# Memory scan, last two chunks: a new vector's three parts side by side in the score matmuls

### Which function is being tuned?

```
def step(carry, xs):                       # 96 time steps, one after the other
    cp, cm = carry                         # parameters and their momentum, per batch element
    k_t, v_t, q_t, a_t, th_t, e_t = xs
    g = vmap(grad(loss))(cp, k_t, v_t)     # loss: mean((silu(k W0 + k P0)(W1 + P1) - v)^2)
    nm = m * e_t - th_t * g
    np_ = p * (1 - a_t) + nm
    return (np_, nm), mlp(np_, q_t)
```

### Which lines change?

Parts of the new vector side by side.

In chunks 4 and 5 the score matmuls of `forward_scores` become three for each weight block: part w of the old vectors meets parts 0 to 2-w of the new one in one matmul of 24, 16 or 8 columns. The results lie in three sets of columns in PSUM (`score_h3`, 240 columns). DVE adds them with one `reduce_sum` into a new SBUF tile `score_sum` and waits for that; `weigh` then reads the scores there, not in PSUM. `score_y`, `first_y` and `first_h` move to other columns of the same PSUM bank. Chunks 0 to 3 keep the six matmuls.

```diff
+        score_sum, score_summed = sb("score_sum", [128, 2, NCH - 1, 2 * QB]), sem("score_summed")
...
+        score_h3 = lambda g: ps[:, g, 0:3 * (NCH - 1) * 2 * QB].rearrange("p (m c j) -> p m c j", m=3, c=NCH - 1)
-        score_y = lambda g: ps[:, g, 128:128 + (NCH - 1) * 2 * QB]...
-        first_y = lambda g: ps[:, g, 256:256 + QB]
-        first_h = lambda g: ps[:, g, 320:320 + 4 * QB]
+        score_y = lambda g: ps[:, g, 256:256 + (NCH - 1) * 2 * QB]...
+        first_y = lambda g: ps[:, g, 352:352 + QB]
+        first_h = lambda g: ps[:, g, 384:384 + 4 * QB]
...
-                            for cc in range(c):
+                            for cc in range(c if c >= APART else 0):
+                                for b2 in range(2):
+                                    for a in range(2):
+                                        for w in range(3):
+                                            MM(score_h3(g)[:, 0:3 - w, cc, b2 * QB:(b2 + 1) * QB], h_f[:, cc, w, a, (2 * b2 + g) * GW:(2 * b2 + g + 1) * GW],
+                                               h_now[:, g, 0:3 - w, (2 * a + b2) * QB:(2 * a + b2 + 1) * QB], start=a + w == 0, stop=True, skip_group_check=True)
+                            for cc in range(c if c < APART else 0):
...
-                            weigh(s, coef_y, score_h, g, k, (scaled, minus_v, this_chunk))
+                            if c >= APART:
+                                V.reduce_sum(score_sum[:, g, 0:c, :], score_h3(g)[:, :, 0:c, :].rearrange("p m c j -> p c j m"), AX.X).then_inc(score_summed, 1)
+                                dve.wait_ge(score_summed, 2 * (t - APART * NC) + g + 1)
+                            weigh(s, coef_y, (lambda g: score_sum[:, g, :, :]) if c >= APART else score_h, g, k, (scaled, minus_v, this_chunk))
```

More of the change, by code:

```diff
@@ L1398, in memory_scan @@
         score_h = lambda g: ps[:, g, 0:(NCH - 1) * 2 * QB].rearrange("p (c j) -> p c j", c=NCH - 1)
-        score_y = lambda g: ps[:, g, 128:128 + (NCH - 1) * 2 * QB].rearrange("p (c j) -> p c j", c=NCH - 1)
-        first_y = lambda g: ps[:, g, 256:256 + QB]
-        first_h = lambda g: ps[:, g, 320:320 + 4 * QB]
+        score_h3 = lambda g: ps[:, g, 0:3 * (NCH - 1) * 2 * QB].rearrange("p (m c j) -> p m c j", m=3, c=NCH - 1)
+        score_y = lambda g: ps[:, g, 256:256 + (NCH - 1) * 2 * QB].rearrange("p (c j) -> p c j", c=NCH - 1)
+        first_y = lambda g: ps[:, g, 352:352 + QB]
+        first_h = lambda g: ps[:, g, 384:384 + 4 * QB]
         hh = lambda g: ps[:, 2 + g, 0:GW]
```

### What does the profiler show before the change?

How to read it: one execution, slowest core, us unless ns; L and a number is a source line. 1 busy time by engine, 2 the same in 40 slices (tenths; PEclk the granted TensorE clock), 3 DMA queues, 4 the chain that set the end, 5 groups by cost and what they waited for, 6 DMA issues and landing times. The chain is left out here.

```text
span 4830.5 us, 123138 instructions
## 1 busy us (share of the span) xinstructions
PE 4060.1 (84%) x50796; PEld 3447.1 (71%) x50796; DVE 2715.6 (56%) x9674; ACT 500.8 (10%) x981; POOL 657.0 (14%) x1709
## 2 busy tenths in 40 slices
PE   7999999999999997876575767879889879987687
PEld 5888887778888975444255666778888879876544
DVE  4544444154444532237568888887887776771412
ACT  0101001301001022112110000000000000001111
POOL 1000000000000000000023232231222221222121
PEclk9999999999999998777555555555555555556678
DMA  1000000000000000000030100000000000003111
GB/s 34 15 15 2 15 15 2 2 14 6 15 1 15 1 2 9 15 4 0 19 81 26 32 24 29 23 23 27 23 26 20 17 26 17 20 16 91 24 35 27
DMA packets 189743, 97.03 MB, mean 20 GB/s; under 512 B 139462, under 2 KB 172534, under 8 KB 188631
## 3 DMA queue, kind: packets, MB, share of 16 engines
q1 hardware_dynamic: 183574, 84.19, 7.4%
q10 hardware_dynamic: 4626, 7.39, 0.4%
q0 software_dynamic: 1280, 2.10, 0.2%
HBM read 76.11 MB, written 15.96 MB: 19 GB/s over the span
## 5 line engine op out<-in xcount | busy, mean ns | idle before, releaser
L1603 PE MATMUL sc_ps<-H,sc_cols 128*128 128x128 f32 x1536 | 394.3, 438 | 0.0
L1594 PE MATMUL sc_ps<-sc_h_now,sc_h_f 128*128 128x8 bf16 x11520 | 332.0, 168 | 73.7 <-DVE sc_h_now L1718 73.2
L1594 PEld LDWEIGHTS sc_ps<-sc_h_now,sc_h_f 128*128 128x128 bf16 x11520 | 319.9, 104 | 80.9 <-DVE sc_h_now L1718 80.0
L340 PEld LDWEIGHTS im_acc<-im_cwt,im_chan 128*128 128x128 f32 x2048 | 268.7, 191 | 123.0 <-issue 123.0
L427 DVE COPY im_chan<-im_ring 128x512 f32<-128x512 f32 x256 | 173.5, 688 | 306.6 <-PE im_ring L296 306.6
L1603 PEld LDWEIGHTS sc_ps<-H,sc_cols 128*128 128x128 f32 x1536 | 342.3, 328 | 0.0
L448 ACT ACTIVATE im_a<-im_acc 128x512 f32<-128x512 f32 x256 | 152.8, 597 | 1440.7 <-PE im_acc L340 1440.7
L338 PE MATMUL im_acc<-im_u,im_e 97*128 97x512 f32 x512 | 265.3, 599 | 37.4 <-DVE im_chan L427 37.4
L340 PE MATMUL im_acc<-im_cwt,im_chan 128*128 x2048 | 270.1, 274 | 0.0
L203 POOL DMA_DIRECT2D image_rows<-im_ho x16 | 9.5, 601 | 1823.2 <-DVEq L439 1823.2
L423 DVE COPY im_u<-im_ring 80x512 f32<-80x512 f32 x256 | 176.0, 687 | 144.8 <-PE im_ring L290 144.8
(11 more groups left out here) (394 smaller groups left out, 7585.4 us busy)
## 6 DMA issues: line engine op xcount, KB each, us to landing
sc_g_row<-mem_g_rows_dram SPq DMA_DIRECT2D x96, 256.0 KB, 3.5
im_wbd<-in_c_mix_dram SPq DMA_DIRECT2D x32, 400.0 KB, 5.8
sc_w_row<-mem_w_rows_dram SPq DMA_DIRECT2D x192, 64.0 KB, 2.5
sw_g_all<-sw_gates SPq DMA_DIRECT2D x8, 768.0 KB
mem_hist_h_dram<-sc_hist_h ACTq DMA_DIRECT2D x6, 512.0 KB, 3.1
mem_hist_dz_dram<-sc_hist_dz ACTq DMA_DIRECT2D x6, 512.0 KB, 3.9
mo_hist_dz<-mem_hist_dz_dram SPq DMA_DIRECT2D x8, 384.0 KB, 6.3
mo_hist_h<-mem_hist_h_dram SPq DMA_DIRECT2D x8, 384.0 KB, 6.5
```

What stands on the lines that cost most here:

```text
L340: mm = MM(acc[:, p % 2, m:512:4], chan[:, p % 2, m * 128:(m + 1) * 128], cwt[:, bass.ds(l, 1), :].rearrange("p a c -> p (a c)"), start=Fal ...
L1594: MM(score_h(g)[:, cc, b2 * QB:(b2 + 1) * QB], h_f[:, cc, w, a, (2 * b2 + g) * GW:(2 * b2 + g + 1) * GW], now(a, b2, m), start=n == 0, sto ...
L1603: mm = MM(hh(g), cols[:, b2, :], prod[:, g, a, b2 * GW:(b2 + 1) * GW], start=a + b2 == 0, stop=a + b2 == 2)
```

### How fast was the old version?

| | us |
|---|---|
| median of 3 runs | 4805.38 |
| lowest, highest | 4797.8, 4815.11 |
| the profiled execution: time | 4832.4 |
| its span, first to last instruction | 4830.5 |
| stretch of chunk 4 (3617 to 3929 us) | 312 |
| stretch of chunk 5 (3978 to 4341 us) | 363 |

### What was predicted before the run?

A step was taken as one chain hopping between PE and DVE, neither free to run ahead. Group 1's 46 us, minus 9 at group 0, plus 2 in first steps: 39 us off 4805 gives 4766 us, range 4744 to 4792.

### What happened to the run time?

Change in run time: -0.91%.

The changed kernel takes 4764.17 us (median of 5 runs, 4757.27 to 4773.8), against 4805.38 before (5 runs, 4797.8 to 4816.34). The ratio is 0.9909, with a 95% interval from 0.9888 to 0.993: about 41 us less, where 39 were forecast. The profiled execution spans 4762.2 us. Chunks 4 and 5 themselves differ by some 45 us between the two profiles.

What follows compares the result with a forecast made beforehand.

Steps and rivals of the forecast that it cites:

- FS's price: One group's score matmuls: 3.36 to 1.76 us in chunk 5, 2.72 to 1.44 in chunk 4, as line 1635.
- FS1: Group 1's score matmuls, on the chain in all steps: 16 steps at 1.60 and 16 at 1.28 us, 46 us gained.
- DVE keeps up at group 1: DVE's waits at group 1 hold the saving plus the reduction: 2.00 us in chunk 5, 1.63 in chunk 4.
- The reduction: DVE's new sum of the three sets of columns: 0.40 us in chunk 5 and 0.35 us in chunk 4.
- Group 0: Group 0's weighing, with reduction and SBUF reads, ends 0.3 us later in 15 steps of each chunk: 9 us lost.
- the port: Group 0's new two-SBUF-input pairs, lines 1696 and 1697, wait for POOL instructions: 39 us gained, 51 without it.
- The 51 us: Rival: new pairs at group 0's weighing not held up by POOL; some 51 us gained, 4754 us; chance 0.12.
- First steps: Each chunk's first step: group 0's earlier scores count in full less the reduction, 0.9 and 1.2 us, 2 us together.
- The sum: Whole kernel, all terms: 46 - 9 + 2 = 39 us less, 4766 us.
- DVE became the bound at group 1: Rival: chunk 4's late steps lack slack at group 1, 13 us go; 26 us gained, 4779 us; chance 0.10.
- The clock: Rival, place not given: counted with the outcomes within about 0.3%, 14 us, of no change; chance 0.07.

Runs made afterwards that it cites:

- e1: The changed kernel, but only group 1's score matmuls take the new form, group 0 keeps six matmuls: 4767.73 us, ratio 0.9899 to the kernel before.
- e2: The changed kernel, but only group 0's score matmuls take the new form: 4820.05 us, ratio 0.9998 to the kernel before.
- e4: The changed kernel without the reduction and the second and third set of columns, first set read from PSUM: 4762.74 us, ratio 0.9882 to the kernel before.
- e3: The changed kernel, but DVE writes the sum to free PSUM columns instead of SBUF: 4776.64 us, ratio 0.9912 to the kernel before.
- e5: The changed kernel, but POOL starts z_prod only once group 0's weighed scores are ready, chunks 4 and 5: 4745.54 us, ratio 0.9853 to the kernel before.
- e6: The changed kernel, but POOL starts z_prod only once group 0's weighed scores are ready, chunks 1 to 5: 4718.09 us, ratio 0.9794 to the kernel before.

### Why was the prediction right?

**FS's price.** Right. The new form takes 1.74 to 1.76 us for 60 matmuls, as line 1635 did, though its results lie 80 PSUM columns apart.

**FS1.** Right: 46 us forecast over 32 steps, 45.8 measured in 30; e1 and e2 show that it is the whole gain. It is 1.69 us a step in chunk 5 where 1.60 were put down. One part of the difference shows in the timelines: before, in early steps, FP0's matmuls also stood behind `hh` of group 0 on PE (the load at 4019.75 came while `hh` still ran). They began 0.25 us behind the weighing in the first three steps of chunk 5, and 0.06 us after the change; over the 30 steps that is 0.9 us of the 2.6 that exceed 15 x 1.60 + 15 x 1.28. What makes up the rest stays open.

**DVE keeps up at group 1.** Right. Its first wait is nearly gone, the one ahead of `coef_h` is still 19.2 us in chunk 5 and 11.7 in chunk 4, and e4 shows group 1's reduction to be free.

**The reduction.** 0.40 and 0.35 us forecast; 403 and 353 ns measured.

**Group 0.** The sign was right, the size wrong. Forecast: 0.3 us later in 15 steps of each chunk, 9 us. Measured, in the 14 steps of each chunk that the table has without the first: 4.1 us in chunk 4 (0.29 us a step, as said) and 0.7 us in chunk 5. Step 12 of chunk 5 came nearly as worked out (0.4 us from `silu(1)`, for 0.45 to 0.65); its steps 4 to 11, for which only a mean was put down, lost next to nothing. The mis-sized part is the port: 39 us if the new pairs are held up, 51 if not, 12 us for it; e3, where they are not, gains 45.5 us in the 30 steps, the changed kernel 44.7. The Trainium skill ("SBUF — State Buffer", "Who interferes with whom") says that a VectorE instruction with two SBUF inputs contends with a GpSimd instruction that reads SBUF. For the single instruction the runs agree: 1199 ns at most with the sum in SBUF, 232 with it in PSUM. The 51 us took it that the old pairs would then wait as before and early steps gain. But POOL's work in this window is the same in both kernels, and in e3 the old pairs wait longer than in the changed kernel (50.8 us for 48.7). The reading that fits is that each POOL instruction is waited for about once, whichever pair meets it first. In step 12 line 1704 also got in ahead of POOL's line 1511.

**First steps.** 2 us forecast; the weighing of group 0 ends 0.9 and 1.15 us sooner there.

**The sum.** 45.8 - 4.8 + 2.0, and 1.6 from the first column, which no term forecast, make the 44.7 us of the 30 steps. The loss at group 0 was put at nearly twice its size, and the sum is small enough not to show it: the interval of the measured gain, 34 to 54 us, holds both 39 and 44.7.

**The rivals.** DVE became the bound at group 1 only at its first wait. The clock did not move in chunk 4 and hardly in chunk 5: 0.52 and 0.50 after, against 0.52 in both the earlier trace rows. So chunk 5 lost the little time at the upper level, which was this rival's condition, and still became 26 us shorter:

```profile
3604.00:3915.00 311.00, 245.78 (x5865) 232.45 (x5865) 259.34 (x1312) 10.02 (x39) 83.72 (x240) 0.52 0.06 20
3945.00:4285.00 340.00, 282.33 (x7115) 268.58 (x7111) 271.87 (x1337) 6.90 (x30) 82.53 (x236) 0.50 0.06 18
```

### What carries over to other kernels?

Half of an engine's saved time can be worth all and the other half nothing: ask at each place who waits for whom, and price only the place where the other engine waits. Matmuls of few columns cost by the weight block here (28 to 29 ns for 8 to 24 columns, at a granted clock of 0.50 to 0.52), so laying operands side by side pays while the engine that adds the results has a wait to spend. Where one engine's instructions hold up another's, count the blocking engine's instructions in the window, not the blocked ones: here the added blocked instructions mostly took waits over, and moving the blocking work out of the window (e5, e6) was worth more than taking the added ones out of its reach (e3).

### What was not expected of the hardware?

How little it costs to add two instructions that can be blocked to a chain that already has four beside the same POOL work: 0.8 us over 30 steps (e3), some 3 us at the weighing itself, while moving that work away gave 22.6 (e5). The rest was as the rows of before had it.
